# Output stage with all tiles on chip, store before the other buffer's load, and expert 0's W1 one chunk at a time

### Which function is being tuned?

```python
# for one core: x is [2048, 1024], 16 heads of 64, 8 experts with hidden size 4096
a  = attention(layernorm(x)) @ Wo + bo            # first attention, causal
x1 = x + layernorm(a)
h  = layernorm(x1)
u  = h + attention(layernorm(h)) @ Wp + bp        # second attention, causal
h2 = layernorm(u)
top_v, top_i = top_k(h2 @ gate_W + gate_b, 2)
w  = softmax(top_v)
for e in range(8):                                # only the two chosen experts count
    u = u + w_full[:, e] * (gelu(h2 @ W1[e] + b1[e]) @ W2[e] + b2[e])
out = x1 + layernorm(u)
```

### Which lines change?

The output stage keeps all 16 tiles of both tensors in the weight buffers W1C and W2C (FX and FU become views of them). SyncE issues all loads of x1s once the last W1 matmul is done, all loads of u_rows once the last scatter-add has landed, and then the stores, each when its tile is done. The mean and variance of a tile go to columns of their own, ScalarE makes the reciprocal deviation and adds the negated, scaled mean to the x1 tile, and VectorE adds the scaled u tile two tiles later. The two router tiles AH and HT that lay in FX and FU now lie in YS and B2B. In both residual stages SyncE issues the store of tile tt, and after it the load of tile tt+1 into the other buffer; in the first one, the load of a weight (WS[0] from wb_h[3]) moves from ahead of tile 12's store to ahead of tile 14's. For expert 0 GpSimd issues a chunk of W1 when the chunk before it has landed, where it was the one before that. Semaphores for tiles and for the new hand-over (v_fin, s_fin) are left out of the diff.

```diff
@@ -212,8 +212,6 @@
         B2B = sbx("B2B", [128, 1024], F32)
         B1T = sbx("B1T", [128, 256], F32)
         B1V = [sbx("B1V%d" % i, [128, 32], F32) for i in range(2)]
-        FX = [sbx("FX%d" % i, [128, 1024], F32) for i in range(2)]
-        FU = [sbx("FU%d" % i, [128, 1024], F32) for i in range(2)]
         exp_ctx.close()
 
 
@@ -225,6 +223,9 @@
 
         XL = [X[tt % 2][:] if tt < 12 else SL[3 + (tt - 12) // 2][:].bitcast(F32)[:, (tt % 2) * 1024:(tt % 2) * 1024 + 1024]
               for tt in range(NT)]
+
+        FX = [W1C[tt // 2][:].bitcast(F32)[:, (tt % 2) * 1024:(tt % 2) * 1024 + 1024] for tt in range(NT)]
+        FU = [W2C[tt // 2][:].bitcast(F32)[:, (tt % 2) * 1024:(tt % 2) * 1024 + 1024] for tt in range(NT)]
         banksb = [b.bitcast(BF16) for b in banks]
         fbb = [f[:].bitcast(BF16) for f in fb]
 
@@ -251,8 +252,8 @@
         lstr = RC[:, 128:192]
         METAF = META[:].bitcast(F32)
 
-        AH = [FX[0][:].bitcast(BF16), FX[1][:].bitcast(BF16)]
-        HT = FU[0][:].bitcast(BF16)[:, 0:32 * NTL]
+        AH = [YS[0][:].bitcast(BF16), YS[1][:].bitcast(BF16)]
+        HT = B2B[:].bitcast(BF16)[:, 0:32 * NTL]
         BV = MID[:, 0:5 * 32 * NTL]
 
 
@@ -354,16 +357,17 @@
             q.dma_start(out=WS[2][:], in_=wb_h[2]).then_inc(d_wl[2], 16)
             for tt in range(NT):
                 sl = tt % 2
-                if tt == 12:
+                if tt == 14:
                     q.wait_ge(d_cw[3], 16)
                     q.wait_ge(t_f, DONE["O", 0, 3, 3])
                     q.dma_start(out=WS[0][:], in_=wb_h[3]).then_inc(d_wl[0], 16)
                 q.wait_ge(v_x1, tt + 1)
                 q.dma_start(out=x1s_r[tt], in_=X[sl][:]).then_inc(d_x1s[sl], 16)
-                if tt + 2 < NT:
-                    q.wait_ge(v_z, 17 + tt)
-                    q.wait_ge(d_x1s[sl], 16 * (tt // 2 + 1))
-                    q.dma_start(out=X[sl][:], in_=x_r[tt + 2]).then_inc(d_x[sl], 16)
+                if 1 <= tt < NT - 1:
+
+                    q.wait_ge(v_z, 16 + tt)
+                    q.wait_ge(d_x1s[1 - sl], 16 * ((tt - 1) // 2 + 1))
+                    q.dma_start(out=X[1 - sl][:], in_=x_r[tt + 1]).then_inc(d_x[1 - sl], 16)
             q.wait_ge(v_f, DONE["O", 0, 3])
             q.dma_start(out=BOB[:], in_=fbp_h.partition_broadcast(128)).then_inc(d_bob, 16)
 
@@ -389,30 +393,25 @@
                         q.dma_start(out=XL[12 + k], in_=x1s_r[12 + k]).then_inc(d_xl[k], 16)
                 q.wait_ge(v_u, tt + 1)
                 q.dma_start(out=u_h[tt * 128:(tt + 1) * 128, :], in_=XL[tt]).then_inc(d_ust[sl], 16)
+                if 1 <= tt < 11:
+                    q.wait_ge(v_z, 32 + tt)
+                    q.wait_ge(d_ust[1 - sl], 16 * ((tt - 1) // 2 + 1))
+                    q.dma_start(out=X[1 - sl][:], in_=x1s_r[tt + 1]).then_inc(d_x[1 - sl], 16)
                 q.wait_ge(v_z, 33 + tt)
                 q.dma_start(out=h2_h[tt * 128:(tt + 1) * 128, :],
                             in_=Z[(tt // 4) % 2][:, (tt % 4) * 1024:(tt % 4 + 1) * 1024]).then_inc(d_h2, 16)
-                if tt + 2 < 12:
-                    q.wait_ge(d_ust[sl], 16 * (tt // 2 + 1))
-                    q.dma_start(out=X[sl][:], in_=x1s_r[tt + 2]).then_inc(d_x[sl], 16)
-
-            q.wait_ge(t_tab, 1)
+
+            q.wait_ge(t_h, NV * 32)
             for tt in range(NT):
-                sl = tt % 2
-                if tt >= 2:
-                    q.wait_ge(v_out, tt - 1)
-                    q.wait_ge(d_out[sl], 16 * (tt // 2))
-                q.dma_start(out=FX[sl][:], in_=x1s_r[tt]).then_inc(d_fx[sl], 16)
-                if tt == 0:
-                    q.wait_ge(d_add, 16 * NTL)
-                q.dma_start(out=FU[sl][:], in_=u_h[tt * 128:(tt + 1) * 128, :]).then_inc(d_fu[sl], 16)
-                if tt >= 1:
-                    q.wait_ge(v_out, tt)
-                    q.dma_start(out=out_r[tt - 1], in_=FX[(tt - 1) % 2][:]).then_inc(d_out[(tt - 1) % 2], 16)
-            q.wait_ge(v_out, 16)
-            q.dma_start(out=out_r[15], in_=FX[1][:]).then_inc(d_out[1], 16)
-            q.wait_ge(d_out[0], 128)
-            q.wait_ge(d_out[1], 128)
+                q.dma_start(out=FX[tt], in_=x1s_r[tt]).then_inc(d_fx, 16)
+            q.wait_ge(t_y, NV * 8)
+            q.wait_ge(d_add, 16 * NTL)
+            for tt in range(NT):
+                q.dma_start(out=FU[tt], in_=u_h[tt * 128:(tt + 1) * 128, :]).then_inc(d_fu[tt], 16)
+            for tt in range(NT):
+                q.wait_ge(v_out, tt + 1)
+                q.dma_start(out=out_r[tt], in_=FX[tt]).then_inc(d_out, 16)
+            q.wait_ge(d_out, 16 * NT)
 
 
         def pool(g):
@@ -507,8 +506,8 @@
             g.wait_ge(t_f, DONE["Q", 1, 3])
             for c in range(8):
 
-                if c >= 2:
-                    g.wait_ge(d_w1[c - 2], 32)
+                if c >= 1:
+                    g.wait_ge(d_w1[c - 1], 32)
                 load_w1(0, c)
             g.wait_ge(v_meta, 1)
             g.wait_ge(v_ix, 1)
@@ -1237,18 +1236,22 @@
                                     op0=OP.mult).then_inc(v_ys, 1)
 
 
-            here[0] = 2 * N_UNIT
-            for tt in range(NT):
-                sl = tt % 2
-                v.wait_ge(d_fu[sl], 16 * (tt // 2 + 1))
-                stats(FU[sl], 0)
-                stats(FU[sl], 1)
-                deviation()
-                m, r = answered()
-                mine(v.tensor_scalar(out=FU[sl][:], in0=FU[sl][:], scalar1=m, scalar2=r, op0=OP.subtract, op1=OP.mult))
-                v.wait_ge(d_fx[sl], 16 * (tt // 2 + 1))
-                v.wait_ge(v_own, own[0])
-                v.tensor_tensor(out=FX[sl][:], in0=FX[sl][:], in1=FU[sl][:], op=OP.add).then_inc(v_out, 1)
+            for tt in range(NT + 2):
+                if tt < NT:
+                    bn = RW[:, 256 + 12 * (tt % 4):268 + 12 * (tt % 4)]
+                    v.wait_ge(d_fu[tt], 16)
+                    mine(v.bn_stats(out=bn[:, 0:6], in_=FU[tt][:, 0:512]))
+                    mine(v.bn_stats(out=bn[:, 6:12], in_=FU[tt][:, 512:1024]))
+                    v.wait_ge(v_own, own[0])
+                    mine(v.bn_aggr(out=RW[:, 2 * tt:2 * tt + 2], in_=bn))
+                    v.wait_ge(v_own, own[0])
+                    v.tensor_scalar(out=RW[:, 32 + tt:33 + tt], in0=RW[:, 2 * tt:2 * tt + 1], scalar1=-1.0, scalar2=None,
+                                    op0=OP.mult).then_inc(v_fin, 1)
+                if tt >= 2:
+                    k = tt - 2
+                    v.wait_ge(s_fin, k + 1)
+                    v.scalar_tensor_tensor(out=FX[k], in0=FU[k], scalar=RW[:, 80 + k:81 + k], in1=FX[k],
+                                           op0=OP.mult, op1=OP.add).then_inc(v_out, 1)
 
 
         def act(s):
@@ -1333,7 +1336,17 @@
                         s.wait_ge(t_y, (n - 1) * 8 + hc // 4 + 1)
                     s.activation(out=MID[:, hc * 256:(hc + 1) * 256], in_=banks[hc % 4][:, 0:256], func=AF.Gelu,
                                  bias=B1V[n % 2][:, hc:hc + 1]).then_inc(s_gelu, 1)
-            answer(2 * N_UNIT)
+
+            s.wait_ge(d_fx, 16 * NT)
+            for tt in range(NT):
+                s.wait_ge(v_fin, tt + 1)
+                mine(s.activation(out=RW[:, 64 + tt:65 + tt], in_=RW[:, 2 * tt + 1:2 * tt + 2], func=AF.Ln, bias=EPS))
+                s.wait_ge(s_own, own[0])
+                mine(s.activation(out=RW[:, 80 + tt:81 + tt], in_=RW[:, 64 + tt:65 + tt], func=AF.Exp, scale=-0.5))
+                s.wait_ge(s_own, own[0])
+                mine(s.activation(out=RW[:, 96 + tt:97 + tt], in_=RW[:, 32 + tt:33 + tt], func=AF.Identity, scale=RW[:, 80 + tt:81 + tt]))
+                s.wait_ge(s_own, own[0])
+                s.activation(out=FX[tt], in_=FX[tt], func=AF.Identity, bias=RW[:, 96 + tt:97 + tt]).then_inc(s_fin, 1)
 
         block = ctx.enter_context(nc.Block())
```

More of the change, by code:

```diff
@@ L278, in build_nc @@
         d_add = sem("d_add")
-        d_fx = [sem("d_fx0"), sem("d_fx1")]
-        d_fu = [sem("d_fu0"), sem("d_fu1")]
-        d_out = [sem("d_out0"), sem("d_out1")]
+        d_fx = sem("d_fx")
+        d_fu = [sem("d_fu%d" % i) for i in range(NT)]
+        d_out = sem("d_out")
         v_set = sem("v_set")
@@ L300, in build_nc @@
         v_ys = sem("v_ys")
+        v_fin = sem("v_fin")
         v_out = sem("v_out")
@@ L317, in build_nc @@
         s_gelu = sem("s_gelu")
+        s_fin = sem("s_fin")
         wsrc = lambda w: w.rearrange("(kc p) d -> p kc d", p=128)
```

### What did one profiled run look like?

One profiled execution on the slowest core, in us unless ns is written; L12 is line 12 of the kernel. 1 busy time (PEld: TensorE's weight loads), 2 busy tenths in 40 slices (PEclk: granted clock), 3 DMA queues, 4 the chain that ended last, 5 costly groups with the idle time before them and its releaser, 6 DMA issues.

```text
span 2852.1 us, 45185 instructions; the slowest of 8 cores (2767.6 to 2852.1 us)
## 1 busy us (share of the span) xinstructions
PE 2447.8 (86%) x16208; PEld 1296.9 (45%) x16208; DVE 708.7 (25%) x1279; ACT 1004.6 (35%) x1670; POOL 633.5 (22%) x736
## 2 busy tenths in 40 slices
PE   5999997993999988882989999999999999999920
PEld 2433332231433322232657656666666666667600
DVE  4522243453422232345111111111111111111035
ACT  0355665750356655650223222222222222223200
POOL 0001000000011010001354353333333433333100
PEclk9999998996999998895999999999999999999965
DMA  9999999999999999956965951289653215471146
GB/s 179 152 111 105 147 147 151 144 144 152 134 112 113 133 127 156 160 130 142 159 99 95 287 82 23 47 279 299 219 190 103 42 24 167 123 274 30 16 133 228
DMA packets 108837, 396.02 MB, mean 139 GB/s; under 512 B 48592, under 2 KB 48848, under 8 KB 90064
## 3 DMA queue, kind: packets, MB, share of 16 engines
q0 software_dynamic: 85440, 309.00, 62.3%
q1 hardware_dynamic: 23184, 84.12, 9.3%
HBM read 749.20 MB, written 182.19 MB: 327 GB/s over the span
## 4 chain that ended last, share of the span: by engine, by line
PE 74%; DMA 14%; DVE 4%; issue 4%; ACT 3%; SPq 0%; another core or an unknown queue 0%; ACTq 0%; DVEq 0%; POOL 0%; POOLq 0%
PE sc L760 24%; PE fb L776 11%; PE cV L776 6%; PE cS L776 6%; DMA x1s<-X 4%; PE sc L657 4%; PE cV L679 4%; PE fb L584 4%; PE fb L578 3%; PE fb L581 3%; PE cS L679 3%; DMA u_rows<-X 3%; PE fb L588 2%; ACT PR L1310 2%; PE sc L663 2%
## 5 line engine op out<-in xcount | busy, mean ns | idle before, releaser
L760 PE MATMUL sc<-XT,W1C 128*128 128x256 bf16 x5888 | 662.6, 275 | 46.6 <-ACT MID L1334 35.4
L1310 ACT ACTIVATE PR<-sc 128x1024 bf16<-128x1024 f32 (+3 forms) x640 | 561.0, 894 | 382.4 <-PE sc L663 225.0
L1334 ACT ACTIVATE MID<-sc,B1V 128x256 bf16<-128x256 f32 x736 | 337.9, 475 | 1001.0 <-PE sc L760 982.1
L760 PEld LDWEIGHTS sc<-XT,W1C 128*128 128x128 bf16 x5888 | 578.1, 99 | 132.4 <-issue 56.6
L776 PE MATMUL fb<-W2C,MID 128*128 128x512 bf16 x1472 | 439.2, 380 | 0.0
L443 POOL DMA_DIRECT2D web<-cc_W x224 | 112.8, 504 | 1009.3 <-DMA web<-cc_W 731.0
L657 PE MATMUL sc<-SL,KT 64*128 64x512 bf16 (+3 forms) x1280 | 236.6, 365 | 65.2 <-ACT PR L1310 62.1
L776 PE MATMUL cV<-W2C,MID 128*128 128x512 bf16 x736 | 280.0, 380 | 0.0
L776 PE MATMUL cS<-W2C,MID 128*128 128x512 bf16 x736 | 279.9, 380 | 0.0
L475 POOL DMA_INDIRECT W2C<-web,WIX x176 | 174.7, 993 | 396.7 <-PE fb L776 383.6
L679 PE MATMUL cV<-PR,VT 128*64 128x512 bf16 (+3 forms) x1280 | 242.4, 377 | 5.7 <-DVE SL L1010 4.9
(11 more groups left out here) (150 smaller groups left out, 1582.6 us busy)
## 6 DMA issues: line engine op xcount, KB each, us to landing
web<-cc_W POOLq DMA_DIRECT2D x224, 512.0 KB
X<-xcore SPq DMA_DIRECT2D x24, 512.0 KB, 9.6
WS<-wb SPq DMA_DIRECT2D x5, 2048.0 KB, 27.3
x1s<-X SPq DMA_DIRECT2D x16, 512.0 KB, 16.5
W1C<-cc_W POOLq DMA_DIRECT2D x16, 512.0 KB
FX<-x1s SPq DMA_DIRECT2D x16, 512.0 KB, 3.6
W2C<-cc_W POOLq DMA_DIRECT2D x16, 512.0 KB
FU<-u_rows SPq DMA_DIRECT2D x16, 512.0 KB, 4.6
```

The costliest lines, as they stand in the source:

```text
L760: i = t.matmul(out=banks[hc % 4][:, 0:256], lhsT=W1C[c][:, kc * 512 + (hc % 4) * 128:kc * 512 + (hc % 4) * 128 + 128], rhs=XT[v % 2][:, kc ...
L1310: s.activation(out=PR[u % RING][:].rearrange("p (h c) -> p h c", h=2)[:, :, j * 128:512], in_=sc[u % 2][:].rearrange("p (h c) -> p h c", h ...
L1334: s.activation(out=MID[:, hc * 256:(hc + 1) * 256], in_=banks[hc % 4][:, 0:256], func=AF.Gelu, bias=B1V[n % 2][:, hc:hc + 1]).then_inc(s_g ...
```

### What were the times without the change?

| what | us |
|---|---|
| time, median of 3 runs | 2886.72 |
| lowest and highest of them | 2837.32, 3092.05 |
| the profiled execution | 2853.7 |
| its span, slowest core (core 3) | 2852.1 |
| spans of all cores | 2767.6 to 2852.1 |
| PE busy | 2447.8 |
| ACT busy | 1004.6 |
| DVE busy | 708.7 |
| mean granted TensorE clock, core 3 | 0.934 |

### What happened to the run time?

Faster: a run takes 1.4% less time than it did.

The changed kernel took 2828.2 us (median of 20 runs, 2802.27 to 3105.92) against 2869.7 us for the kernel before in the same series (2837.32 to 3097.6). The ratio is 0.9859, 95% interval 0.9823 to 0.9894: about 40 us, or 1.4%, faster. That is clear of zero and within 2%, the outcome that had been given a chance of 0.20. The profiled execution has a span of 2812.0 us on its slowest core, now core 1; before it was 2852.1 us on core 3.

The account below looks back on a forecast made before the run. Stores and loads that hold up SyncE in the residual stages and router, and a tail then bound by VectorE: 20 + 15 + 8 + 40 = 83 us off the profiled 2854 gives 2771, stated as 2775 us, range 2715 to 2830.

Parts of the forecast that it names:

- Output stage: From the last scatter-add to the end: VectorE binds at 3.2 us for each of 16 tiles; 111 becomes about 70, 40 off.
- the fill: Output stage: filling and draining the tile sequence together add about 12 us to VectorE's 52 us.
- the last scatter-adds: Before the output stage: the early residual loads slow the last adds by some 5 us.
- x1 stage: Second residual stage of the first attention block: loads wait only for the other buffer's older store; 20 us off.
- The weight load's place: x1 stage: 2 MB of weights move behind tiles 12 and 13; part of the 20 us off, with later loads counted against.
- u stage: Stores and loads alternate in pairs, period some 15 us; TensorE only partly held there, 15 us off.
- Router: Store of h2, 25.91 us beside expert 0's loads: with one chunk outstanding, some 8 us off.
- The rival named for a slower result: Attention stages: 24 tiles each expose 5 us of a later load, tail stays 100 us: about 2960 us; slower by over 2%: 0.04.

### Why was the prediction right in direction and wrong in size?

The forecast was 2775 us (2715 to 2830), some 83 us off the profiled execution of 2854 us. The time fell by about 40 us, from a median of 2869.7 to 2828.2, a ratio of 0.9859; a gain of over 2% had been given a chance of 0.76. The median is near the upper end of the range, but the effect was half of the forecast one. **The main cause of the gain is the output stage, which fell from 111.7 to 56.3 us; the main cause of the shortfall is SyncE's new order, which cost time where it had been counted as a gain.** By the mean of cores 4 to 7, the output stage alone ran 60.3 us faster than before; the new order alone ran 11.6 us slower; everything but the new order ran 63.9 us faster, and the whole change 46.6.

- **Output stage: mechanism right, size too small.** 40 us were counted, 111 to about 70; it took 56.3. VectorE does bind: its two statistics and its pass took 0.69 + 0.60 and 1.28 us, with little besides, about 2.9 us for each tile where 3.2 had been taken, 46.8 us for all (2762.05 to 2808.9). The other terms were too large: the fill is one load of 5.55 us and the drain 3 us of the last store, not 12 in all, and the last scatter-adds, charged with 5 us for the early loads, took 6.54 and 6.01 us against 5.99 and 6.09 before, since those loads had landed by then.
- **x1 stage: this step failed.** SyncE was to issue each load behind the store of the tile before it, so that it waits only for an older store of its buffer. The forecast set the price of these later loads, and of the later weight load, at no more than 25 of the 45 us by which a store behind the 2 MB of weights and the load after it had held the stage, and took 20 us off. The stage became 6.7 us longer, because the later loads cost more than that. Beside the conversion of the expert weights, the second transfer of a pair lands late: in the old order the load was first, landed in 10.4 us (median of core 3) and the store behind it took 16.4; in the new order on the same core loads of 14 to 21 us stand in the chain of waits one after another, and an add of 1.24 us and the next issue must follow each. The twelfth tile's x1 was finished 15.2 us later than before (mean of the cores), some 1.4 us for each tile, and the fourteenth's 23.4 us later. With the conversions held back from about 540 us on, transfers landed in 3 to 4 us, and the lag of the new order did not grow from the ninth tile to the fourteenth (13.6 and 12.9 us).
- **The weight load's place: about the forecast gain, and not enough.** The stall was not removed but moved: the load of the last tile went out behind the weights and landed after 35.45 us. From the fourteenth tile's x1 to the last one's took 72.5 us before and 55.5 after, so 17.0 us came off, against 23.4 lost until then: together the 6.4 by which its last tile came later. That is read from the traces; no run separates the place from the order.
- **u stage: the same error.** A period of (18.5 + 12) / 2, some 15 us, was forecast by letting two transfers overlap as if each kept its own speed. The stage took 7.6 us more in place of 15 less: 20.3 us from one store to the next, where it had been 19.6. With the old order put back it was 9.0 us shorter again. No run frees the engines in this stage, so that the later load is the cause here too is argued from the x1 stage.
- **Router: right.** 8 us were counted, 5.4 measured, and 5.1 with one W1 chunk outstanding as the only edit. With that edit the h2 stores fell from 25.9 to 6.9 us, but the stretch to the first visit shortened by only 5.
- **Left out: the visits.** Nothing was charged to them, and 3.9 us came in the mean, most of it from core 1, whose visits took 19.6 us more. With the output stage alone cores 0 and 1 even took some 60 us more for their visits, with the code of the visits unchanged. The cause was not tried.

The terms by means over the cores: +6.7 + 7.6 - 5.4 + 3.9 - 55.4 is -42.6, against -42.5 for the spans, where -20, -15, -8, 0 and -40 were forecast.

The rival named for a slower result, loads issued later and exposed in both attention stages, was the right mechanism at the wrong price: 5 us for each of 24 tiles, where some 1.4 us came in the x1 stage up to the twelfth tile and less than 1 in the u stage, and its output stage of 100 us did not come.

The Trainium skill, page "DMA: Bandwidth & Descriptors", section "Queues, rings and completion order", says that each DMA engine takes turns between the queues that have work, and that within a queue descriptors are taken up in order. The trace agrees in what it can show: beside the conversions (DMA share 0.98 to 1.01 between 400 and 640 us on the eight cores of the changed kernel) the second transfer of a pair landed in 16.4 us (old order) and 16.6 (the new order alone) and the first in 10.4 and 11.1, by medians of core 3, and load and store swap with the order of issue.

### What carries over to other kernels?

Where the DMA engines were full, the order within a pair of load and store decided which of the two was late: issue first the one that an engine waits for, and don't count a freed wait as a gain before asking what the transfer will then stand behind. A slow transfer that is not on the chain of waits costs nothing: in the second half of the x1 stage three tiles took 59.6 us with stores of 15 to 16 us, and 59.8 with stores of 2.6. A serial load, compute, store loop at the end of a kernel is worth unrolling into buffers that are free by then: it became as long as its busiest engine plus one load. Moving a big transfer out of one small transfer's way puts it in another's; look for the next small one behind it.

### What was not expected of the hardware?

- 8 MB of loads asked for at the start of the last W2 matmuls landed beside them, while the DMA engines moved 353 GB/s (2711 to 2730 us on core 1), and at next to no cost: the first load of u_rows was issued 17.0 us after the last matmul (2739.09 to 2756.05), in place of 16.5 before (2724.40 to 2740.88 on core 3).
- In the output stage the DMA engines moved 300 GB/s at a share of 0.76 with 16 loads queued ahead of the stores, against 222 GB/s at 0.61 before: 395 against 364 GB/s for each unit of share.
- With one chunk of W1 (two loads of 512 KB on GpSimd's queue) outstanding in place of two, 256 KB stores of another queue landed in 6.9 us in place of 25.9.
- Which half of a chip is the quiet one was not the same everywhere: the 23 visits, with unchanged code, took 1319 to 1332 us on cores 4 to 7 and 1347 to 1437 on cores 0 to 3 in six kernels, and on another chip, with the conversions held back, 1319 to 1328 on cores 0 to 3 and 1347 to 1455 on cores 4 to 7.
